# The softmax exponential of a flamingo attention kernel, in one piece of ScalarE or in eight with bias and accumulator

## Chip, cores and metric

One core of a Trainium2 chip. The metric is the device time of one launch in microseconds (us), the median of three runs. The profile is one execution on that core.

## What is computed

For 8 batches of 512 tokens of width 512: a gated cross attention on a context of 77 tokens plus one null key, then a gated linear layer chosen by a router. Cut to what matters here:

```python
q, k, v = heads(layer_norm(x) @ Wq), heads(context @ Wk), heads(context @ Wv)   # 16 heads of 64
k, v = concat(null_k, k), concat(null_v, v)                                     # 78 keys
sim  = einsum('bhid,bhjd->bhij', q * s, k * s)
attn = softmax(where(mask, sim, -max), axis=-1)
out  = layer_norm(einsum('bhij,bhjd->bhid', attn, v) @ Wout)
x = x + tanh(g_xattn) * out
x = x + tanh(g_ffn) * (layernorm(x) @ W[idx] + b[idx])
```

All of it is float32. The kernel gets the precision of the large products by splitting each operand in a high and a low part and adding three matmuls.

## The kernel before

The work is cut in units. A unit is one batch `b` and one pair of heads `u` (0 to 7), with index `g = 8 b + u`; there are 64. Each engine runs a function `slot(b, u)` once for every unit: batch 0 is written out, batches 1 to 6 are a loop of eight slots, batch 7 is written out, and three more slots (batch 8, units 0 to 2) drain what is in flight. The engines are programmed apart from each other, each has its own fixed order, and only semaphores join them (`when(engine, semaphore, count)` is a wait, L301).

Software pipelining spreads a unit over four slots. In slot g TensorE (the `slot` of `block.tensor`) does, in this order:

1. the query product of unit g in PSUM bank WORK (12 matmuls, helper `three`, L479 to L481);
2. eight transposes of the probabilities of unit g-2 (L596) into banks WORK+1 and WORK+2;
3. the output product of unit g-3 (12 matmuls, L479 to L481);
4. in some slots four transposes of `xin` or `zn` in bank WORK (L488, L540), then the first half of the scores of unit g, once `q_lo` is there;
5. `weigh_values` of unit g-2 (L562, four matmuls; the PV product below), which waits for both halves of `p_t` (semaphore `s_pt`);
6. in some slots transposes in bank WORK+2 and the linear layer of the batch before (units 5 to 7);
7. the second half of the scores, which goes in the same PSUM region as the first and so waits for VectorE's `unmask` of the first half (L1005, semaphore `s_masked`).

The softmax of unit g-1 is worked on in slot g. The tile is `prob[:, i, n, :]`: 128 tokens by 8 groups n (four token tiles, two heads) by 78 keys, 624 columns in all, in two buffers i. VectorE adds the mask while it moves the scores out of PSUM (L1005, two halves) and takes the maximum of each group at the end of the unit's own slot (`s_top`, L1094). In the next slot GpSimd subtracts it (L1196), ScalarE takes the exponential in place (L774), VectorE sums (L1039) and takes the reciprocal (L1042), and GpSimd multiplies (L1205). In the drain, where there is no unit of its own to work on, VectorE does both of GpSimd's steps (L1031, L1045).

ScalarE's order in a slot: `norm_z` in units 5 to 7 (L750); `q_hi` (L770); the exponential (L774); `keys_hi` in units 2 and 7 (L738, two instructions); the two copies of the turned probabilities of unit g-2 into `p_t` (L785); `norm_z` in unit 4; `y_out` of three tiles in unit 2 (L746); `xt_hi` or `zt_hi` (L676, L757); `o_hi` (L800), which waits for the PV product; more `xt_hi`, `zt_hi`, `y_out`.

VectorE's order in a slot: steps of the normalisations; `q_lo` (L1035); a wait for the exponential, the sum, the reciprocal; then `x1_stats`, `y_gain` (L960) and `x1` (L967) in some units, `keys_lo` in units 2 and 7 (L935), statistics of x; the first `unmask`; `xt_lo`, `zt_lo`, `o_lo` (L1081); the second `unmask`; the maximum. `q_lo` comes ahead of the wait for the exponential, and the first `unmask` behind it. The second wait of interest is `s_prob`: GpSimd's product of unit g-1 must be there for TensorE's transposes in slot g+1.

Of the kernel before, what the change touches and what calls it, by code (L numbers as in the profile page):

```python
# [26 lines left out]
ALU = mybir.AluOpType  # L27
ACT = mybir.ActivationFunctionType
AX = mybir.AxisListType
# [7 lines left out]
def flamingo_program(nc, x, ctx_t, mask, g_xattn, g_ffn, g_norm, null_kv, w_q, w_kv, w_out, g_out,  # L37
# [7 lines left out]
    TT = N // P  # L45
# [15 lines left out]
    def sb(name, shape, dt=F32):  # L61
        return stack.enter_context(nc.sbuf_tensor(name, shape, dt))

    def sem(name):
        return stack.enter_context(nc.semaphore(name))
# [5 lines left out]
    with stack:  # L71
# [14 lines left out]
        bias = sb("bias", [P, D])  # L86
# [22 lines left out]
        s_top = sb("s_top", [P, 2 * TT])  # L109
        s_sum = sb("s_sum", [P, 2 * TT])  # L110
# [24 lines left out]
        prob = sb("prob", [P, 2, 2 * TT, JN])  # L135
# [63 lines left out]
        s_exp = sem("s_exp")  # L199
# [10 lines left out]
        s_top_ok = sem("s_top_ok")  # L210
        s_sum_ok = sem("s_sum_ok")
        s_rcp_ok = sem("s_rcp_ok")
# [17 lines left out]
        s_sub = sem("s_sub")  # L230
# [62 lines left out]
        def spread(ap):  # L293

            return ap.rearrange("p (g o) -> p g o", o=1).to_broadcast([P, 2 * TT, JN])
# [5 lines left out]
        def when(engine, semaphore, count):  # L301

            if not isinstance(count, int) or count > 0:
                engine.wait_ge(semaphore, count)
# [20 lines left out]
        def has(b):  # L325

            if isinstance(b, int):
                return b < B, b + 1 < B, 0 < b < B
            return True, True, True

        def unit_back(b, u, lag):

            there = not isinstance(b, int) or 0 <= NU * b + u - lag < NU * B
            return there, (u - lag) % NU
# [328 lines left out]
        def _(act):  # L663
# [23 lines left out]
            def values_left(n, bank):  # L687
                m, rows = value_rows(n)
                if m >= 2:
                    act.wait_ge(s_v_out[m % 2], 16 * (m // 2))  # L690
                act.wait_ge(s_v_mm, n + 1)
                act.activation(v_st[0:rows, m % 2, 0:512], ps[0:rows, bank, :], ACT.Copy).then_inc(s_v_act, 1)
# [8 lines left out]
                           accum_out=route[:, 9, 0:1]).then_inc(s_ra, 1)  # L701
# [30 lines left out]
            def keys_hi(b, h):  # L732

                when(act, s_k_in[h], 16 * (b + 1))
                when(act, s_s_mm, 2 * (NU * (b - 1) + (h + 1) * HALF))
                for e in range(2):
                    rows = slice(DH * e, DH * (e + 1))
                    act.activation(k_bd[rows, 0, h * HALF:(h + 1) * HALF, JN * e:JN * e + J], k_raw[rows, h],  # L738
                                   ACT.Copy).then_inc(s_k_hi[h], 1)
# [8 lines left out]
            def norm_z(b, t):  # L748
                when(act, s_z_nmr, TT * (b - 1) + t + 1)
                act.activation(zn[:, t % 2, :], row[:, t, :], ACT.Identity, bias=z_nmr[:, t:t + 1],  # L750
                               scale=z_rstd[:, t:t + 1]).then_inc(s_zn, 1)
# [8 lines left out]
            def slot(b, u):  # L760
                cur, nxt, prev = has(b)
                g = b * NU + u
                sv, _ = unit_back(b, u, 1)
                pv, _ = unit_back(b, u, 2)
                if prev and u >= 5:
                    norm_z(b, u - 4)
                if cur:
                    when(act, s_s_mm, 2 * g)
                    when(act, s_q_mm, g + 1)
                    act.activation(q_hi[:], ps[:, WORK, :], ACT.Copy).then_inc(s_q_hi, 1)  # L770
                if sv:
                    when(act, s_sub, g)
                    i = (u - 1) % 2
                    act.activation(prob[:, i, :, :], prob[:, i, :, :], ACT.Exp).then_inc(s_exp, 1)  # L774
                if cur and u == 2:
                    keys_hi(b, 1)
                if nxt and u == NU - 1:
                    keys_hi(b + 1, 0)
                if isinstance(b, int) and b == 0 and u in V_LATE:
                    values_left(V_LATE[u][0], (V_LATE[u][0] - 4) % 4)  # L780
                if pv:
                    when(act, s_pv_mm, g - 2)
                    for e in range(2):
                        when(act, s_pt_mm, 2 * (g - 2) + e + 1)
                        act.activation(p_t[:, e, :], ps[0:JN, turned_bank(b, u) + e, :], ACT.Copy).then_inc(s_pt, 1)  # L785
                if prev and u == 4:
                    norm_z(b, 0)
                if prev and u == 2:
                    when(act, s_res_in, 16 * b)
                    for t in range(3):  # L790
                        y_out(b, t)
                for t in X_TURN_5.get(x_slot(b, u), []) if nxt else []:
                    x_hi(b + 1, t, WORK)
                if prev and u >= 5:
                    z_hi(b, u - 4, WORK)
                if pv:
                    if not last_unit(b, u, 2):
                        when(act, s_y_mm, TT * (g - 2))
                    when(act, s_pv_mm, g - 1)
                    act.activation(output_of(b, u, 2)[0][:], ps[:, WORK + 1, :], ACT.Copy).then_inc(s_o_hi, 1)  # L800
                for t in X_TURN_7.get(x_slot(b, u), []) if nxt else []:
                    x_hi(b + 1, t, WORK + 2)
                if prev and u == 4:
                    z_hi(b, 0, WORK + 2)
                if prev and u == 2:
                    y_out(b, 3)
                for n in splits_in(b, u):
                    if n == W_O + 2:
                        act.wait_ge(s_v_mm, 2 * VT)
                    split_hi(n)  # L810
# [13 lines left out]
        def _(dve):  # L824
# [184 lines left out]
            def slot(b, u):  # L1009
                cur, nxt, prev = has(b)  # L1010
                g = b * NU + u
                sv, _ = unit_back(b, u, 1)
# [13 lines left out]
                    x_norm(b + 1, t)  # L1026
                for t in X_STATS_A.get(x_slot(b, u), []) if nxt else []:
                    x_stats(b + 1, t)
                if sv and not cur:
                    dve.wait_ge(s_top_ok, g)  # L1030
                    dve.tensor_tensor(prob[:, (u - 1) % 2, :, :], prob[:, (u - 1) % 2, :, :], spread(s_top[:]),  # L1031
                                      ALU.subtract).then_inc(s_sub, 1)
                if cur:
                    when(dve, s_q_hi, g + 1)
                    dve.tensor_tensor(q_lo[:], ps[:, WORK, :], q_hi[:].bitcast(F32), ALU.subtract)\  # L1035
                        .then_inc(s_q_lo, 1)
                if sv:
                    when(dve, s_exp, g)
                    dve.tensor_reduce(s_sum[:], prob[:, (u - 1) % 2, :, :], AX.X, ALU.add).then_inc(s_sum_ok, 1)  # L1039
                    when(dve, s_sum_ok, g)  # L1040
                    when(dve, s_prob, g - 1)
                    dve.reciprocal(s_rcp[:], s_sum[:]).then_inc(s_rcp_ok, 1)  # L1042
                if sv and not cur:
# [47 lines left out]
                if cur:  # L1091
                    unmask(b, u, 1)
                    when(dve, s_masked, 2 * g + 2)
                    dve.tensor_reduce(s_top[:], prob[:, u % 2, :, :], AX.X, ALU.max).then_inc(s_top_ok, 1)  # L1094
                for n in splits_in(b, u):
                    split_lo(n)

            run(dve, slot)


# [5 lines left out]
            for t in (0, 2):  # L1106
                n = t + 1
# [46 lines left out]
        def _(pool):  # L1154
# [34 lines left out]
            def slot(b, u):  # L1189
                cur, nxt, prev = has(b)  # L1190
                g = b * NU + u
                sv, _ = unit_back(b, u, 1)
                i = (u - 1) % 2
                if sv and cur:
                    when(pool, s_top_ok, g)
                    pool.tensor_tensor(prob[:, i, :, :], prob[:, i, :, :], spread(s_top[:]), ALU.subtract)\  # L1196
                        .then_inc(s_sub, 1)
                if prev and u == 3:
                    when(pool, s_y_var, b)
                    pool.tensor_tensor(y_rstd[:], y_var[:], half_neg[:], ALU.pow).then_inc(s_y_rstd, 1)  # L1200
                if prev and u == 4:
                    z_power(b, 0)
                if sv and cur:
                    when(pool, s_rcp_ok, g)
                    pool.tensor_tensor(prob[:, i, :, :], prob[:, i, :, :], spread(s_rcp[:]), ALU.mult)\  # L1205
                        .then_inc(s_prob, 1)
                for t in {0: [0, 1], 1: [2, 3]}.get(x_slot(b, u), []) if nxt else []:
                    x_power(b + 1, t)
                if prev and u >= 4:
                    if u == 4 and not (isinstance(b, int) and b > 1):  # L1210
                        pool.wait_ge(s_bias, 1)
                    add_bias(b, u - 4)
                if prev and 4 <= u < 7:
                    z_power(b, u - 3)
# [48 lines left out]
```

## Time and profile before

| | |
|---|---|
| median of 3 runs | 755.5 us (755.33 to 755.79) |
| the profiled execution, first to last instruction | 754.3 us |
| TensorE busy | 734.3 us, 97% |
| VectorE busy | 542.8 us, 72% |
| ScalarE busy | 304.8 us, 40% |
| GpSimd busy | 269.2 us, 36% |

The busy shares are means over the whole program. The start (weights are loaded and split, keys and values computed) takes some 45 us, a batch in the loop 86 us, the drain with the last normalisation and linear layer some 40 us. A "releaser" behind a row is what ended the idle time before it. Busy time of a matmul row is not TensorE at its peak, since consecutive matmuls overlap in it.

### The profile page before, as it was taken

Reading aid. Unit: us, or ns where it says so; the run is one execution under the profiler, and the core shown is the slowest. Engines: PE = TensorE matmul, PEld = TensorE weight load, DVE = VectorE, ACT = ScalarE, POOL = GpSimd, SP = SyncE. Lnnn points to the kernel's source line nnn. Section 1 sums busy time; section 2 is a strip of 40 time slices with the busy share of each in tenths; the row PEclk is TensorE's granted clock in tenths of the full one; section 3 lists DMA queues with packets and bytes.
Section 4 is the critical chain, followed back from the end, with each engine's and each line's share of the span. In section 5 each row is a group of like instructions: output and inputs, shape, how many; then the busy total and the mean of one; then the engine's idle time right before and its main releaser. Section 6 shows DMA issues by size and latency. Waiting matters only on the chain.

```text
span 754.3 us, 11667 instructions
## 1 busy us (share of the span) xinstructions
PE 734.3 (97%) x3946; PEld 581.0 (77%) x3946; DVE 542.8 (72%) x1022; ACT 304.8 (40%) x524; POOL 269.2 (36%) x247
## 2 busy tenths in 40 slices
PE   5899999999999999999999999999999999999996
PEld 5887777777877787777777787778777778778765
DVE  4856877886579765887479865888569865587565
ACT  5634444543235442544335432544335423434331
POOL 2102434354233432344233533344333432244313
PEclk9999999999999999999999999999999999999999
DMA  7772340200122002100012002020020001000102
GB/s 225 241 248 100 102 148 18 68 16 24 42 72 64 8 28 83 47 34 22 28 74 76 5 31 83 17 63 22 14 83 25 0 36 64 29 0 16 70 5 79
DMA packets 29247, 45.50 MB, mean 60 GB/s; under 512 B 10641, under 2 KB 10657, under 8 KB 29225
## 3 DMA queue, kind: packets, MB, share of 16 engines
q1 hardware_dynamic: 28933, 44.87, 17.8%
q0 software_dynamic: 288, 0.35, 0.2%
q8 instruction: 13, 0.21, 0.1%
q14 instruction: 9, 0.07, 0.0%
q10 hardware_dynamic: 4, 0.00, 0.0%
HBM read 31.77 MB, written 13.43 MB: 60 GB/s over the span
## 4 chain that ended last, share of the span: by engine, by line
PE 92%; DVE 3%; ACT 2%; DMA 1%; issue 1%; POOL 0%; SPq 0%; ACTq 0%; DVEq 0%
PE ps L479 25%; PE ps L481 24%; PE ps L480 24%; PE ps L562 8%; PE ps L596 7%; PE ps L488 2%; PE ps L540 2%; DMA stage<-in_L_xattn_Wkv 1%; DVE row L967 0%; DVE row L960 0%; DVE y_stat L1104 0%; POOL prob L1196 0%; ACT p_t L785 0%; DVE z_stat L972 0%; ACT o_hi L800 0%
## 5 line engine op out<-in xcount | busy, mean ns | idle before, releaser
L1196 POOL TENSOR_TENSOR prob<-prob,s_top 128x624 f32<-128x624 f32 x63 | 93.3, 1481 | 295.7 <-DVE s_top L1094 295.7
L1205 POOL TENSOR_TENSOR prob<-prob,s_rcp 128x624 f32<-128x624 f32 x63 | 82.8, 1314 | 126.6 <-DVE s_rcp L1042 126.6
L770 ACT ACTIVATE q_hi<-ps 128x512 fp32r<-128x512 f32 x64 | 38.1, 596 | 164.2 <-PE ps L481 164.2
L479 PE MATMUL ps<-wo_hi,o_hi 128*128 128x512 f32 x252 | 104.3, 414 | 0.0
L479 PE MATMUL ps<-xt_hi,wq_hi 128*128 (+1 forms) x256 | 103.0, 402 | 0.0
L481 PE MATMUL ps<-xt_lo,wq_hi 128*128 (+1 forms) x256 | 100.5, 392 | 0.0
L480 PE MATMUL ps<-xt_hi,wq_lo 128*128 (+1 forms) x256 | 100.0, 390 | 0.0
L481 PE MATMUL ps<-wo_lo,o_hi 128*128 128x512 f32 x252 | 99.5, 395 | 0.0
L480 PE MATMUL ps<-wo_hi,o_lo 128*128 128x512 f32 x252 | 99.5, 395 | 0.0
L1005 DVE TENSOR_TENSOR prob<-ps,mask_bias 128x312 f32<-128x312 f32 x128 | 61.1, 477 | 38.0 <-PE ps L481 37.7
L1081 DVE TENSOR_TENSOR o_lo<-ps,o_hi 128x512 fp32r<-128x512 f32 x63 | 43.5, 690 | 42.6 <-ACT o_hi L800 42.6
L479 PE MATMUL ps<-k_bd,q_hi 128*128 128x156 f32 x256 | 72.2, 282 | 0.2 <-DVE prob L1005 0.2
L800 ACT ACTIVATE o_hi<-ps 128x512 fp32r<-128x512 f32 x63 | 37.7, 599 | 84.5 <-PE ps L562 84.5
L481 PE MATMUL ps<-k_bd,q_hi 128*128 128x156 f32 x256 | 70.5, 275 | 0.0
L480 PE MATMUL ps<-k_bd,q_lo 128*128 128x156 f32 x256 | 70.4, 275 | 0.0
L562 PE MATMUL ps<-p_t,v_sb 78*64 78x512 f32 x256 | 69.0, 617 | 1.4 <-ACT p_t L785 1.4
L785 ACT ACTIVATE p_t<-ps 78x512 f32<-78x512 f32 x128 | 68.3, 584 | 0.3
L596 PE MATMUL ps<-ident,prob 128*78 128x128 f32 x512 | 66.3, 272 | 1.0 <-DVE prob L1005 1.0
L750 ACT ACTIVATE zn<-row,z_nmr,z_rstd 128x512 f32<-128x512 f32 x32 | 25.9, 815 | 100.6 <-DVE z_nmr L989 100.6
L1035 DVE TENSOR_TENSOR q_lo<-ps,q_hi 128x512 fp32r<-128x512 f32 x64 | 43.9, 686 | 31.0 <-ACT q_hi L770 30.2
L596 PEld LDWEIGHTS ps<-ident,prob 128*78 128x78 f32 x512 | 56.6, 117 | 11.4 <-DVE prob L1005 1.2
L479 PEld LDWEIGHTS ps<-k_bd,q_hi 128*128 128x128 f32 x256 | 48.7, 190 | 18.8 <-DVE prob L1005 16.5
(129 smaller groups left out, 1508.1 us busy)
## 6 DMA issues: line engine op xcount, KB each, us to landing
xin<-in_x SPq DMA_DIRECT2D x32, 256.0 KB, 3.1
x_res<-in_x SPq DMA_DIRECT2D x8, 1024.0 KB, 5.1
out<-row SPq DMA_DIRECT2D x30, 256.0 KB, 2.0
stage<-in_L_xattn_Wkv SPq DMA_DIRECT2D x6, 512.0 KB, 6.5
k_dram<-k_st SPq DMA_DIRECT2D x8, 308.0 KB, 4.6
k_raw<-k_dram SPq DMA_DIRECT2D x16, 154.0 KB, 2.7
v_sb<-v_dram SPq DMA_DIRECT2D x16, 154.0 KB
stage<-in_L_xattn_Wq SPq DMA_DIRECT2D x4, 512.0 KB, 4.8
```

Of the source, the lines that this page charges most:

```text
L479: pe.matmul(out_ap, a_hi, b_hi, start=(first and n == 0), stop=False)
L480: pe.matmul(out_ap, a_lo, b_hi, start=False, stop=False)
L481: mm = pe.matmul(out_ap, a_hi, b_lo, start=False, stop=(last and n == len(terms) - 1))
L562: mm = pe.matmul(ps[DH * e:DH * (e + 1), WORK + 1, :], v_sb[:, cols], p_t[:, e, :], start=True, stop=True)
L596: mm = pe.transpose(ps[0:JN, turned_bank(b, u) + e, t * P:(t + 1) * P], prob[:, u % 2, 2 * t + e, :], ident[:])
L770: act.activation(q_hi[:], ps[:, WORK, :], ACT.Copy).then_inc(s_q_hi, 1)
L785: act.activation(p_t[:, e, :], ps[0:JN, turned_bank(b, u) + e, :], ACT.Copy).then_inc(s_pt, 1)
L1005: dve.tensor_tensor(prob[:, u % 2, 4 * half:4 * half + 4, :], psum_scores, mask_bias[:, bass.ds(b, 1), :].to_broadcast([P, 4, JN]), ALU.ad ...
L1035: dve.tensor_tensor(q_lo[:], ps[:, WORK, :], q_hi[:].bitcast(F32), ALU.subtract)\
L1081: dve.tensor_tensor(lo[:], ps[:, WORK + 1, :], hi[:].bitcast(F32), ALU.subtract)\
L1196: pool.tensor_tensor(prob[:, i, :, :], prob[:, i, :, :], spread(s_top[:]), ALU.subtract)\
L1205: pool.tensor_tensor(prob[:, i, :, :], prob[:, i, :, :], spread(s_rcp[:]), ALU.mult)\
```

## The change

ScalarE no longer waits for GpSimd's subtraction but for the maximum itself (and for the reciprocal of the unit before, since it now writes `s_sum`, which that reads). It takes the exponential in eight instructions, one for each group of 78 columns, each with the negated maximum of its group as bias and with the sum of the group from the accumulator (`accum_out`). VectorE's maximum is stored negated. GpSimd's subtraction, VectorE's in the drain, and VectorE's sum are left out. Nothing else is moved.

```diff
@@ block.scalar, slot @@
                 if sv:
-                    when(act, s_sub, g)
+                    when(act, s_top_ok, g)
+                    when(act, s_rcp_ok, g - 1)
                     i = (u - 1) % 2
-                    act.activation(prob[:, i, :, :], prob[:, i, :, :], ACT.Exp).then_inc(s_exp, 1)
+                    for n in range(2 * TT):
+                        e = act.activation(prob[:, i, n, :], prob[:, i, n, :], ACT.Exp, bias=s_top[:, n:n + 1],
+                                           accum_out=s_sum[:, n:n + 1])
+                    e.then_inc(s_exp, 1)
@@ block.vector, slot @@
-                if sv and not cur:
-                    dve.wait_ge(s_top_ok, g)
-                    dve.tensor_tensor(prob[:, (u - 1) % 2, :, :], prob[:, (u - 1) % 2, :, :], spread(s_top[:]),
-                                      ALU.subtract).then_inc(s_sub, 1)
...
                 if sv:
                     when(dve, s_exp, g)
-                    dve.tensor_reduce(s_sum[:], prob[:, (u - 1) % 2, :, :], AX.X, ALU.add).then_inc(s_sum_ok, 1)
-                    when(dve, s_sum_ok, g)
                     when(dve, s_prob, g - 1)
                     dve.reciprocal(s_rcp[:], s_sum[:]).then_inc(s_rcp_ok, 1)
...
-                    dve.tensor_reduce(s_top[:], prob[:, u % 2, :, :], AX.X, ALU.max).then_inc(s_top_ok, 1)
+                    dve.tensor_reduce(s_top[:], prob[:, u % 2, :, :], AX.X, ALU.max, negate=True)\
+                        .then_inc(s_top_ok, 1)
@@ block.gpsimd, slot @@
-                if sv and cur:
-                    when(pool, s_top_ok, g)
-                    pool.tensor_tensor(prob[:, i, :, :], prob[:, i, :, :], spread(s_top[:]), ALU.subtract)\
-                        .then_inc(s_sub, 1)
```

## Rows read from the trace of the kernel before

**Rows 1.** The page's chain that ended last, and the engines' shares of it.

```profile
PE 92%; DVE 3%; ACT 2%; DMA 1%; issue 1%; POOL 0%; SPq 0%; ACTq 0%; DVEq 0%
```

**Rows 2.** Windows: one batch of the loop; busy us (instructions), granted clock, DMA.

```profile
236.00:322.00 86.00, 86.00 (x467) 67.68 (x466) 63.98 (x122) 34.44 (x61) 32.89 (x30) 1.00 0.14 45
```

**Rows 3.** Waits: engine, line, waited for: us in total, times, longest.

```profile
PE ps L562 <- ACT p_t L785: 1.4, 2, 0.9
```

**Rows 4.** Groups by form, ScalarE: out<-in, shape, count | busy us, mean ns | idle.

```profile
L750 ACT ACTIVATE zn<-row,z_nmr,z_rstd 128x512 f32<-128x512 f32 x32 | 25.9, 815 | 100.6 <-DVE z_nmr L989 100.6
```

**Rows 5.** Timeline of the router's exponential: start, duration (us), instruction.

```profile
18.49 0.30 ACT L700 ACTIVATE route<-route 1x8 f32<-1x8 f32 x1
18.69 0.18 ACT L700 ACTIVATION_READ_ACCUMULATOR route<-route 1x1 f32 x1
```

**Rows 6.** Timeline, ScalarE, units 1, 2, 3, 4, 7 and the next unit 0.

```profile
303.38 0.73 ACT L774 ACTIVATE prob<-prob 128x624 f32<-128x624 f32 x1
304.02 1.06 ACT L785 ACTIVATE p_t<-ps 78x512 f32<-78x512 f32 x2
...
313.52 0.73 ACT L774 ACTIVATE prob<-prob 128x624 f32<-128x624 f32 x1 [0.34 <-POOL prob L1196]
314.16 0.93 ACT L738 ACTIVATE k_bd<-k_raw 64x308 fp32r<-64x308 f32 x2
...
322.60 0.72 ACT L774 ACTIVATE prob<-prob 128x624 f32<-128x624 f32 x1
...
331.77 0.72 ACT L774 ACTIVATE prob<-prob 128x624 f32<-128x624 f32 x1
...
365.40 0.72 ACT L774 ACTIVATE prob<-prob 128x624 f32<-128x624 f32 x1
...
380.48 0.73 ACT L774 ACTIVATE prob<-prob 128x624 f32<-128x624 f32 x1
```

**Rows 7.** Timeline, TensorE, the PV products of the same six units.

```profile
307.48 1.08 PE L562 MATMUL ps<-p_t,v_sb 78*64 78x512 f32 x4
...
316.78 1.08 PE L562 MATMUL ps<-p_t,v_sb 78*64 78x512 f32 x4
...
326.54 1.08 PE L562 MATMUL ps<-p_t,v_sb 78*64 78x512 f32 x4
...
335.46 1.08 PE L562 MATMUL ps<-p_t,v_sb 78*64 78x512 f32 x4
...
369.53 1.08 PE L562 MATMUL ps<-p_t,v_sb 78*64 78x512 f32 x4
...
384.04 1.08 PE L562 MATMUL ps<-p_t,v_sb 78*64 78x512 f32 x4
```

**Rows 8.** Timeline, VectorE: unit 3, and `x1` (L967) of unit 4.

```profile
324.50 0.20 DVE L1042 RECIPROCAL s_rcp<-s_sum 128x8 f32<-128x8 f32 x1
...
325.43 1.53 DVE L967 SCALAR_TENSOR_TENSOR row<-row,y_rstd,x_res 128x512 f32<-128x512 f32 x1
326.88 0.47 DVE L1005 TENSOR_TENSOR prob<-ps,mask_bias 128x312 f32<-128x312 f32 x1
...
332.24 0.75 DVE L967 SCALAR_TENSOR_TENSOR row<-row,y_rstd,x_res 128x512 f32<-128x512 f32 x1
```

**Rows 9.** Timeline of unit 3, TensorE: the scores behind the first unmask.

```profile
327.55 0.34 PE L479 MATMUL ps<-k_bd,q_hi 128*128 128x156 f32 x1
```

**Rows 10.** Timeline of unit 3, GpSimd.

```profile
324.79 1.63 POOL L1205 TENSOR_TENSOR prob<-prob,s_rcp 128x624 f32<-128x624 f32 x1 [0.55 <-DVE s_rcp L1042]
```

**Rows 11.** Timeline, TensorE: the first PV product of all, and the first of the drain.

```profile
68.74 1.08 PE L562 MATMUL ps<-p_t,v_sb 78*64 78x512 f32 x4 [0.53 <-ACT p_t L785]
...
718.29 1.08 PE L562 MATMUL ps<-p_t,v_sb 78*64 78x512 f32 x4
```

**Rows 12.** Timeline of the drain's first slot, VectorE and ScalarE.

```profile
715.33 0.81 DVE L1031 TENSOR_TENSOR prob<-prob,s_top 128x624 f32<-128x624 f32 x1
...
716.18 0.73 ACT L774 ACTIVATE prob<-prob 128x624 f32<-128x624 f32 x1 [2.83 <-DVE prob L1031]
```

## The prediction, made before the changed kernel was run

> **What bounds the kernel now.** I read the chain that ended last first: TensorE holds 92% of it [rows 1]. The table of windows then says whether that is dense: in one batch of the loop TensorE is busy for all of the 86.00 us, at a granted clock of 1.00, while ScalarE has 34.44 and GpSimd 32.89 [rows 2]. TensorE's waits are few; for `p_t` it waits twice in the whole span, 1.4 us [rows 3]. So in the 64 slots no other engine's work costs anything, and taking work from GpSimd and VectorE brings nothing there. What can change the time is a wait that comes newly before a matmul. I therefore read the timeline of one batch, and note for each unit how long what stands behind the exponential lies ready before TensorE comes for it.
>
> The neighbour that matters is on ScalarE itself. Its queue is in order, and behind the exponential stand the two copies of `p_t` of the unit before, for which the PV product waits. In unit 1 the exponential starts at 303.38, the copies start 0.64 later and take 1.06 [rows 6], so they end at 305.08; the PV product starts at 307.48 [rows 7]. The cover is 2.4 us, and a longer exponential eats it.
>
> **The price of a piece.** The nearest row for a piece is the router's exponential, which has the same bias pointer and the accumulator: 0.30 us for 8 columns, and behind it a second instruction of 0.18 us, the read of the accumulator [rows 5]. With two other rows, 624 columns and no pointer in 0.73 us [rows 6] and 512 columns and two pointers (bias and scale) in 0.815 us [rows 4], there are three rows for three unknowns: 0.20 us fixed, 0.09 a pointer, 0.84 ns a column. A piece of 78 columns is then 0.20 + 0.09 + 0.07 = 0.36. The read starts 0.20 after its exponential, thus 0.10 before that ends [rows 5]; the copies of `p_t` likewise start 0.09 before the old exponential ends [rows 6]. With both overlaps a pair costs 0.36 + 0.18 - 0.19 = 0.35 to 0.36 us, and eight pairs T = 2.85 us from the first start to the start of the copies, where it was 0.64. Bounds: below, reads wholly hidden, 8 x 0.26 = 2.1; above, no overlap anywhere, 8 x 0.54 = 4.3; between, only the read's overlap with its own exponential, 8 x 0.445 = 3.55. I take 2.85, since each row that shows a successor on this queue in the 128-row shapes shows the overlap.
>
> The Trainium skill (ScalarE: Activation LUTs, What ACT_TABLE_LOAD costs) gives an ACTIVATE with a pointer bias as 280 ns + 0.833 ns a column and an overlap of 93 ns between neighbours, so 0.345 us for such a piece; with it the batch below would be some 0.5 us cheaper. The trace agrees within 0.02 us on the piece.
>
> **The cost, unit by unit.** The PV product can start at (start of the exponential) + T + 1.06 + 0.10 for the signal, 4.01 later; with `keys_hi` between (0.93, [rows 6]) 4.95 later. Against that stand the starts of rows 7 less those of rows 6; in unit 2 the exponential no longer waits for GpSimd and starts 0.34 sooner, at 313.18.
> - unit 0: 384.04 - 380.48 = 3.56, so TensorE waits 0.45
> - unit 1: 4.10, nothing; units 5 and 6 have the same distance
> - unit 2: 316.78 - 313.18 = 3.60 against 4.95, 1.35
> - unit 3: 326.54 - 322.60 = 3.94, 0.07; but see VectorE
> - unit 4: 335.46 - 331.77 = 3.69, 0.32
> - unit 7: 369.53 - 365.40 = 4.13 against 4.95, 0.82
>
> **VectorE's queue.** The reciprocal waits for the last accumulator, and behind it stand the statistics, `keys_lo` and the first `unmask`, for which the second half of the scores waits. The reciprocal would start at the exponential's start + 3.0; the sum of 0.8 is gone from before it. In unit 3 it stood at 324.50, 1.90 after the exponential's start, so it comes 1.1 later. There `unmask` ended at 327.35 [rows 8] and the scores began at 327.55 [rows 9]; that leaves 0.2, so TensorE waits 0.9 in place of 0.07. In the other units the statistics behind the reciprocal are shorter, or the linear layer stands before the scores, and the wait for PV covers it. In unit 3 part of the chain is `x1` at 1.53 us where the same instruction in unit 4 takes 0.75 [rows 8]: it ends as GpSimd's product, 324.79 to 326.42, has ended [rows 10]. The product moves along with the reciprocal, so I let it stay at 1.53.
>
> The Trainium skill (SBUF — State Buffer, section SBUF: two separate sides) says that VectorE and GpSimd lock one pair of ports and the loser blocks for the whole instruction; that fits these rows. By it, a slightly other order in unit 3 would give `x1` its 0.75 us back.
>
> The sum for a batch: 0.45 + 1.35 + 0.9 + 0.32 + 0.82 = 3.85 us; seven batches 27. In batch 0 there is no cover at all in unit 2, where TensorE waits for `p_t` already [rows 11]: 2.85 - 0.64 = 2.2; its units 3, 5 and 7 have distances like units 0 and 7 here, 0.4, 0.4 and 1.4: 4.4 in all. In the drain the subtraction of 0.81 before the exponential falls away [rows 12], so it starts at 715.36 in place of 716.18; PV could start at 715.36 + 4.01 = 719.37 against 718.29 [rows 11]: 1.1. Together 27 + 4.4 + 1.1 = 32.5 us. GpSimd's 63 subtractions and VectorE's 64 sums are worth nothing, being beside TensorE; the only gain on the path is the 0.8 in the drain, already in the 1.1. GpSimd's product starts some 1 to 1.5 us later than now and its reader, the transposes of the next slot, comes some 6 us after today's end of it: covered, and if that cover were gone it would cost what it overshoots. The new wait for the old reciprocal is met a slot earlier. The profiled execution of 754.3 becomes 786.8; it stands 1.2 under the median of 755.5, so the forecast is 788.
>
> **The rivals.**
> - *The pieces cost more.* If the next piece doesn't start before the read is over, T = 3.55: distances of 4.7 and 5.65 are needed, all eight units wait (1.15, 0.6, 2.05, 1.6, 1.0, 0.6, 0.6, 1.5 = 9.1 a batch), with batch 0 (8.5) and the drain (1.8) 74 us, 830 us. With no overlap at all (T = 4.3) some 15 a batch, 878 us. For it: the router's read has no ACTIVATE behind it, only a table load. Against it: the overlaps at every other pair. 0.17, of which 0.05 lies above 832.
> - *The reads are hidden*, or the pieces run closer than their durations say: T = 2.1, only unit 2 (0.6) and bits of units 3 and 7 remain, 764 us. Chance 0.10. Also within the likeliest case's range: `x1` unblocked, 0.8 a batch less, 782.
> - *Not slower.* The new chain (eight pieces, `keys_hi`, `p_t`) fits in the tightest cover, that of unit 2: 3.60 - 0.93 - 1.16 = 1.5 us for T, 0.19 a pair. Under that TensorE stays dense and the drain's 0.81, less what T exceeds 0.64 by, remains: 755 us give or take 0.5. It would need pieces at half the 0.36 of the row. 0.04: same 0.02, faster 0.02.
> - *The clock.* New gaps of about 1 us in TensorE's stream might lower its granted clock. The page shows full clock through a batch without gaps, so it can't refute it. An estimate: a twentieth to a tenth of the span at half of full clock would take twice its time, 38 to 75 us more; 826 to 863 us. 0.05, of which 0.01 beyond the range.
>
> **How the numbers follow.** The likeliest case, T between 2.7 and 3.1, spans 780 to 800 us and has 0.64; its number is 788. The range leaves out the hidden reads and what is not slower (0.14) and the far ends above (0.06): 772 to 832. Faster means by over 0.2%, about 1.5 us, which is what a measurement of this kernel can tell from none; likewise slower: faster 0.02, same 0.02, slower 0.96.
>
> **What would show it.** ScalarE: pairs of ACTIVATE and accumulator read, 512 each, at a pitch of 0.35 us, and busy time up from 305 to some 450 or more. TensorE: new waits on `p_t` at L562 in units 0, 2, 4 and 7, none or nearly none in 1, 5 and 6, and a wait for `unmask` (L1005) at L479 in unit 3; a batch of 90 us in place of 86. VectorE: longer waits for `prob` L774 before the reciprocal. A pitch under 0.25 or over 0.42, or a wait for `prob` at the transposes (GpSimd's product late), would make the forecast wrong.

## The result: slower, as forecast, by 28.7 us in the profile

The median rose from 755.6 us to 784.6 us (783.26 to 788.16), of four executions each; ratio 1.038, 95% interval 1.0347 to 1.0413. The forecast was 788, range 772 to 832. The profiled execution has 783.0 us from first to last instruction, against 754.3 before.

The page of the changed kernel: busy us (share of the span) and instructions, and the chain that ended last. It answers to [rows 1].

```profile
PE 739.9 (94%) x3946; PEld 582.9 (74%) x3946; DVE 484.6 (62%) x957; ACT 432.8 (55%) x1484; POOL 173.8 (22%) x184
...
PE 67%; ACT 21%; issue 7%; DVE 3%; DMA 1%; SPq 0%; ACTq 0%; POOL 0%; DVEq 0%
```

VectorE lost 58 us of work and GpSimd 95, and the program is longer: neither was what TensorE waited for. ScalarE gained 128 us of work and 21% of the chain. The windows of 86 us in the loop show what is missing in TensorE's stream, where [rows 2] had 86.00 of 86:

```profile
236.00:322.00 86.00, 83.17 (x449) 64.95 (x448) 53.96 (x109) 49.59 (x179) 21.17 (x21) 1.00 0.12 41
```

ScalarE's groups by form: one line for the pieces, one for the second instruction of each.

```profile
L776 ACT ACTIVATE prob<-prob,s_top 128x78 f32<-128x78 f32 x512 | 176.4, 349 | 2.3 <-DVE s_top L1092 2.0
L776 ACT ACTIVATION_READ_ACCUMULATOR prob<-prob,s_top 128x1 f32 x512 | 97.0, 190 | 0.0
```

Their timeline in one unit (unit 0 of batch 3; start, duration), the first two pairs, the last one and the copies of `p_t` behind them, to compare with [rows 6]:

```profile
306.05 0.36 ACT L776 ACTIVATE prob<-prob,s_top 128x78 f32<-128x78 f32 x1
306.31 0.19 ACT L776 ACTIVATION_READ_ACCUMULATOR prob<-prob,s_top 128x1 f32 x1
306.41 0.34 ACT L776 ACTIVATE prob<-prob,s_top 128x78 f32<-128x78 f32 x1
306.66 0.19 ACT L776 ACTIVATION_READ_ACCUMULATOR prob<-prob,s_top 128x1 f32 x1
...
308.47 0.34 ACT L776 ACTIVATE prob<-prob,s_top 128x78 f32<-128x78 f32 x1
308.72 0.19 ACT L776 ACTIVATION_READ_ACCUMULATOR prob<-prob,s_top 128x1 f32 x1
308.81 1.05 ACT L789 ACTIVATE p_t<-ps 78x512 f32<-78x512 f32 x2
```

Each instruction starts 0.09 to 0.10 us before the last one ends, the read as well as the exponential behind it. T, the time from the start of the first piece to the start of the copies, is 308.81 - 306.05 = 2.76 us, 0.345 a pair, where one instruction had 0.64. TensorE's waits for it, from the table of waits and from the timelines of units 0, 2, 3 and 7 (in brackets the idle time before):

```profile
PE ps L562 <- ACT p_t L789: 19.3, 28, 2.3
...
PE ps L479 <- DVE prob L1009: 5.1, 7, 0.8
```

```profile
309.92 1.08 PE L562 MATMUL ps<-p_t,v_sb 78*64 78x512 f32 x4 [0.24 <-ACT p_t L789]
...
329.83 1.08 PE L562 MATMUL ps<-p_t,v_sb 78*64 78x512 f32 x4 [1.15 <-ACT p_t L789]
...
341.39 0.34 PE L479 MATMUL ps<-k_bd,q_hi 128*128 128x156 f32 x1 [0.71 <-DVE prob L1009]
...
384.25 1.08 PE L562 MATMUL ps<-p_t,v_sb 78*64 78x512 f32 x4 [0.63 <-ACT p_t L789]
```

Matmul ends are modelled, so I take what a unit costs from the distance of one `q_hi` (L770) to the next, which follows TensorE. In us, for one batch of the loop:

| kernel | u0 | u1 | u2 | u3 | u4 | u5 | u6 | u7 | batch |
|---|---|---|---|---|---|---|---|---|---|
| before | 8.91 | 9.74 | 9.33 | 9.36 | 9.34 | 12.13 | 12.15 | 14.96 | 85.92 |
| changed | 9.26 | 9.74 | 10.55 | 10.15 | 9.51 | 12.13 | 12.16 | 15.66 | 89.16 |
| difference | 0.35 | 0 | 1.22 | 0.79 | 0.17 | 0 | 0 | 0.70 | 3.24 |
| forecast | 0.45 | 0 | 1.35 | 0.9 | 0.32 | 0 | 0 | 0.82 | 3.85 |

Where the 28.7 us are: six batches of the loop 19.5 (3.25 each), batch 7 3.25 up to the start of its last unit, batch 0 4.7 (78.72 against 74.01), the rest from there to the end 1.0, the start 0.3.

### The profile page after: what moved, and what is told of

Read it like the earlier page. It is cut to its first block, busy times and chain, and to the rows that moved or that the text cites. A ratio compares the mean times of both kernels' runs of the same rounds, so it can differ in the third digit from the quotient of the medians.

```text
span 783.0 us, 12562 instructions
## 1 busy us (share of the span) xinstructions
PE 739.9 (94%) x3946; PEld 582.9 (74%) x3946; DVE 484.6 (62%) x957; ACT 432.8 (55%) x1484; POOL 173.8 (22%) x184
## 4 chain that ended last, share of the span: by engine, by line
PE 67%; ACT 21%; issue 7%; DVE 3%; DMA 1%; SPq 0%; ACTq 0%; POOL 0%; DVEq 0%
PE ps L479 19%; PE ps L481 18%; PE ps L480 18%; ACT prob L776 13%; PE ps L562 8%; ACT p_t L789 5%; PE ps L596 3%; PE ps L488 2%; DMA stage<-in_L_xattn_Wkv 1%; PE ps L540 1%; ACT k_bd L738 1%; DVE row L971 0%; DVE prob L1009 0%; ACT xt_hi L676 0%; DVE row L964 0%
## 5 line engine op out<-in xcount | busy, mean ns | idle before, releaser
L1200 POOL TENSOR_TENSOR prob<-prob,s_rcp 128x624 f32<-128x624 f32 x63 | 80.4, 1275 | 469.8 <-DVE s_rcp L1040 469.8
L776 ACT ACTIVATE prob<-prob,s_top 128x78 f32<-128x78 f32 x512 | 176.4, 349 | 2.3 <-DVE s_top L1092 2.0
L770 ACT ACTIVATE q_hi<-ps 128x512 fp32r<-128x512 f32 x64 | 38.1, 596 | 169.6 <-PE ps L481 169.6
L776 ACT ACTIVATION_READ_ACCUMULATOR prob<-prob,s_top 128x1 f32 x512 | 97.0, 190 | 0.0
L1040 DVE RECIPROCAL s_rcp<-s_sum 128x8 f32<-128x8 f32 x64 | 13.0, 203 | 126.0 <-ACT prob L776 126.0
```

The lines of the kernel that those rows point to most:

```text
L776: e = act.activation(prob[:, i, n, :], prob[:, i, n, :], ACT.Exp, bias=s_top[:, n:n + 1], accum_out=s_sum[:, n:n + 1])
```

## The experiments

The theory: T stands in two queues. On ScalarE the copies of `p_t` are behind it; on VectorE the first `unmask` is behind the wait for it. Nothing else of the change costs or brings anything. The first rival is that only ScalarE's queue counts; the second that the 512 pairs, or what the change takes off the other engines, have an effect of their own. All ratios below are to the kernel before on the same chip.

**e1_bias_only: the pieces without the accumulator.**

```diff
-                        e = act.activation(prob[:, i, n, :], prob[:, i, n, :], ACT.Exp, bias=s_top[:, n:n + 1],
-                                           accum_out=s_sum[:, n:n + 1])
+                        e = act.activation(prob[:, i, n, :], prob[:, i, n, :], ACT.Exp, bias=s_top[:, n:n + 1])
...
                     when(dve, s_exp, g)
+                    dve.tensor_reduce(s_sum[:], prob[:, (u - 1) % 2, :, :], AX.X, ALU.add).then_inc(s_sum_ok, 1)
+                    when(dve, s_sum_ok, g)
```

> The changed kernel, with the eight pieces and the negated maximum as bias, but without the accumulator: VectorE sums as before. Theory (two queues: ScalarE's copies of p_t and VectorE's first unmask both stand behind the pieces): the pitch of a piece falls from 0.344 to 0.26 us, T from 2.76 to 2.1; the PV product waits only in unit 2 (some 0.5 us), but VectorE's sum of 0.8 is back in front of the unmask, so waits of 0.5 and 1.2 us appear in units 0 and 3; a batch of 88 to 89 us, median 775 to 780. Rival (only ScalarE's queue counts): only unit 2 is left, a batch of 86.6, median 761 to 765.

Measured: 771.8 us, ratio 1.021 (1.0166 to 1.0248), a batch of 87.73. ScalarE's timeline in one unit, and TensorE's waits:

```profile
300.63 2.12 ACT L776 ACTIVATE prob<-prob,s_top 128x78 f32<-128x78 f32 x8
302.65 1.05 ACT L788 ACTIVATE p_t<-ps 78x512 f32<-78x512 f32 x2
```

```profile
PE ps L479 <- DVE prob L1008: 8.9, 15, 1.3
...
PE ps L562 <- ACT p_t L788: 5.7, 10, 1.6
```

T is 2.02, 0.25 a piece, so a read adds 0.09. The pattern is the theory's: waits for `p_t` shrink, waits for the unmask grow, in unit 0 (+0.46) and unit 3 (+0.88), against a forecast of 0.5 and 1.2; unit 2 has +0.48. The batch was put too high by some 0.8 us: the three waits that I had named make 88.1 and not 88 to 89, and measured they are 1.8 us in place of 2.2, 0.3 of it in unit 3. Over seven batches that is most of why the median lies below the 775 I had given. 771.8 lies 7 us above the upper end of the 761 to 765 that I had given for ScalarE's queue alone.

**e2_reciprocal_late: VectorE's queue alone is freed.**

```diff
-                if sv:
+                if sv and not cur:
                     when(dve, s_exp, g)
                     when(dve, s_prob, g - 1)
                     dve.reciprocal(s_rcp[:], s_sum[:]).then_inc(s_rcp_ok, 1)
...
                     unmask(b, u, 0)
+                    if sv:
+                        when(dve, s_exp, g)
+                        when(dve, s_prob, g - 1)
+                        dve.reciprocal(s_rcp[:], s_sum[:]).then_inc(s_rcp_ok, 1)
```

> The changed kernel with one move on VectorE: its wait for the exponential and the reciprocal stand behind the first unmask. Theory (two queues): the wait of 0.7 us for the unmask in unit 3 goes, the waits for p_t stay (0.3, 1.2, 0.2, 0.7 in units 0, 2, 4, 7): a batch of 88.4 us, median 777 to 780. If VectorE's queue carried more of the loss than the copies of p_t, the median falls under 770. If GpSimd's product, now later still, comes too late for the powers behind it (z_rstd in unit 4), a wait for zn appears and the median stays at 784.

Measured: 780.2 us, at the upper end of what I had expected, ratio 1.031 (1.0279 to 1.0343), a batch of 88.38. Unit 3 is back at 9.36, the other units keep their waits (9.23, 10.55, 9.51, 15.66 in units 0, 2, 4, 7). VectorE and GpSimd in unit 3, first the changed kernel, then this one:

```profile
339.40 1.53 DVE L971 SCALAR_TENSOR_TENSOR row<-row,y_rstd,x_res 128x512 f32<-128x512 f32 x1
340.86 0.47 DVE L1009 TENSOR_TENSOR prob<-ps,mask_bias 128x312 f32<-128x312 f32 x1
...
338.76 1.62 POOL L1200 TENSOR_TENSOR prob<-prob,s_rcp 128x624 f32<-128x624 f32 x1 [1.48 <-DVE s_rcp L1040]
```

```profile
335.53 0.75 DVE L971 SCALAR_TENSOR_TENSOR row<-row,y_rstd,x_res 128x512 f32<-128x512 f32 x1
337.68 0.48 DVE L1009 TENSOR_TENSOR prob<-ps,mask_bias 128x312 f32<-128x312 f32 x1 [1.40 <-PE ps L481]
...
338.35 1.23 POOL L1204 TENSOR_TENSOR prob<-prob,s_rcp 128x624 f32<-128x624 f32 x1 [3.11 <-DVE s_rcp L1071]
```

Once GpSimd's product no longer runs beside `x1`, that takes 0.75 us in place of 1.53, and the unmask has 1.40 us to spare. The Trainium skill (SBUF — State Buffer, section SBUF: two separate sides) describes the pair of ports that VectorE and GpSimd share as an exclusive lock, for which the loser waits. The trace agrees so far as that `x1` of the changed kernel ends at 340.93, 0.55 us after GpSimd's product (340.38); the product is slowed too, 1.62 against 1.23 us. GpSimd's powers, now later, delay nothing.

**e3_copies_first: ScalarE's queue alone is freed.**

```diff
                     act.activation(q_hi[:], ps[:, WORK, :], ACT.Copy).then_inc(s_q_hi, 1)
+                if pv:
+                    when(act, s_pv_mm, g - 2)
+                    for e in range(2):
+                        when(act, s_pt_mm, 2 * (g - 2) + e + 1)
+                        act.activation(p_t[:, e, :], ps[0:JN, turned_bank(b, u) + e, :], ACT.Copy).then_inc(s_pt, 1)
                 if sv:
                     when(act, s_top_ok, g)
...
-                if pv:
...
```

> The changed kernel with one move on ScalarE: the two copies of p_t stand ahead of the eight pieces, nothing else is moved. Theory (two queues): no wait for p_t is left at the PV product, but the pieces end 1.0 us later, and the first unmask with them: waits for the unmask of some 1.0, 0.7, 1.6, 1.7, 0.6 us in units 0 to 4, a batch of 91 to 92 us, median 790 to 803, slower than the changed kernel. Rival (only ScalarE's queue counts): a batch of 86.0 to 86.8, median 755 to 762.

Measured: 830.8 us, ratio 1.097 (1.0921 to 1.1011). The rival that only ScalarE's queue counts falls: the waits for `p_t` are gone but one, and the program is 46 us longer than the changed kernel. TensorE's waits:

```profile
PE ps L479 <- DVE prob L1009: 35.2, 23, 2.3
...
PE ps L479 <- DVE o_lo L1079: 4.4, 6, 0.7
...
PE ps L562 <- ACT p_t L775: 0.9, 1, 0.9
```

But the size was missed, 831 against at most 803. Two things make it up. The slots at full clock are 10.24, 10.33, 10.97, 11.10, 9.87, 12.15, 12.15 and 15.96 us, 6.9 over the 85.9 of before where my five waits make 5.6; the excess is mainly unit 7 (+1.0, I had nothing). There `keys_lo` begins only after the pieces, runs beside two operations of GpSimd, and takes 2.99 us for the pair in place of 1.9 before (L935):

```profile
309.06 1.23 POOL L1200 TENSOR_TENSOR prob<-prob,s_rcp 128x624 f32<-128x624 f32 x1 [9.16 <-DVE s_rcp L1040]
309.13 2.99 DVE L939 TENSOR_TENSOR k_bd<-k_raw,k_bd 64x308 fp32r<-64x308 f32 x2 [0.15 <-ACT k_bd L738]
...
310.25 1.53 POOL L1166 TENSOR_TENSOR row<-row,bias 128x512 f32<-128x512 f32 x1
```

It was as slow in the changed kernel, where it starts 1.0 us sooner in the slot; in e2, where the reciprocal and with it GpSimd's product come later, the pair takes 0.98 us. Unit 7, first the changed kernel, then e2:

```profile
382.65 2.96 DVE L939 TENSOR_TENSOR k_bd<-k_raw,k_bd 64x308 fp32r<-64x308 f32 x2 [0.15 <-ACT k_bd L738]
```

```profile
291.44 0.98 DVE L939 TENSOR_TENSOR k_bd<-k_raw,k_bd 64x308 fp32r<-64x308 f32 x2 [2.41 <-ACT k_bd L738]
```

So in e3 the slow pair only ends 1.0 us later, and `o_lo` behind it with it, for which TensorE now waits (the 4.4 us above).

And in some batches the same slots are 1.6 us longer, with a stretch at the lower clock (unit 0: 11.84 against 10.24; unit 2: 12.57 against 10.97; unit 3: 12.70 against 11.10); by the mean granted clock of 0.966 some 56 of the 829.6 us lie at half clock, which costs up to 28 us (an estimate; by the mean of 0.995 it is 4 us in the changed kernel). The windows of the first and second half of one unit 3, in the second of which TensorE had waited 1.68 us for the unmask:

```profile
352.00:358.00 6.00, 5.64 (x34) 4.10 (x31) 3.63 (x11) 5.09 (x21) 2.32 (x2) 1.00 0.16 42
...
358.00:364.60 6.60, 5.28 (x20) 4.22 (x21) 6.00 (x11) 0.35 (x1) 1.31 (x2) 0.74 0.03 12
```

**e4_copies_first_reciprocal_late: both queues are freed.** The edits of e2 and e3, and `keys_hi` ahead of the pieces:

```diff
+                if cur and u == 2:
+                    keys_hi(b, 1)
+                if nxt and u == NU - 1:
+                    keys_hi(b + 1, 0)
                 if sv:
                     when(act, s_top_ok, g)
```

> The changed kernel with both moves, and keys_hi ahead of the pieces too. Theory (two queues, and nothing else): both covers are restored, a batch of 86.0 to 86.5 us, median 754 to 761, no more than the kernel before. What could be left is unit 2, where y_out and o_hi now stand behind the pieces (up to 0.5 us). Rival (the 512 pairs cost something beside these two queues, such as the clock or the fetching of instructions): well over 765.

Measured: 755.87 us against 755.86 before, ratio 1.0004 (0.9987 to 1.0022). The window of 86 us in the loop, and of TensorE's waits the longest and the only one for `p_t`:

```profile
236.00:322.00 86.00, 86.00 (x466) 67.68 (x465) 53.07 (x114) 49.94 (x180) 20.41 (x21) 1.00 0.13 44
```

```profile
PE ps L479 <- DVE wk_lo L882: 7.7, 1, 7.7
...
PE ps L562 <- ACT p_t L775: 0.9, 1, 0.9
```

The first is the start of the program, the other the drain. A batch is 85.92 us again, slot by slot as before, with all 512 pairs in it. So the whole loss sits in those two queues, and the second rival falls. TensorE is dense again, so in this order the change is free in the loop, and nothing is left there that it could bring. Of the moves alone, e2 helps little (4 us) and e3 harms; together, with `keys_hi` ahead of the pieces as a third, they give back all 29 us. No run has the first two without the third, so what `keys_hi` alone is worth is not shown.

**e5_subtraction_left_out** (kernel before; output changed as the expectation says):

```diff
-                if sv and cur:
-                    when(pool, s_top_ok, g)
-                    pool.tensor_tensor(prob[:, i, :, :], prob[:, i, :, :], spread(s_top[:]), ALU.subtract)\
-                        .then_inc(s_sub, 1)
...
-                    when(act, s_sub, g)
+                    when(act, s_top_ok, g)
```

> The kernel before, with the subtraction of the maximum left out on GpSimd and, in the drain, on VectorE (the computation is changed: the exponential is taken of the scores themselves). The subtraction lies beside TensorE in 63 of 64 units: median 754.5 to 755.9, no change that can be told; a gain of up to 0.8 us from the drain. If GpSimd's work or its locking of VectorE mattered, several us less.

Measured: 755.3 us, ratio 0.9991 (0.9974 to 1.0008). The 93.3 us that the page of before puts down to L1196 are worth nothing that can be measured.

**e6_before_with_both_moves** (control for e4): the moves of e4 on the kernel before; the part that differs:

```diff
                     unmask(b, u, 0)
+                    if sv:
+                        when(dve, s_exp, g)
+                        dve.tensor_reduce(s_sum[:], prob[:, (u - 1) % 2, :, :], AX.X, ALU.add).then_inc(s_sum_ok, 1)
+                        when(dve, s_sum_ok, g)
+                        when(dve, s_prob, g - 1)
+                        dve.reciprocal(s_rcp[:], s_sum[:]).then_inc(s_rcp_ok, 1)
```

> The kernel before, with the two moves of e4_copies_first_reciprocal_late and nothing of the change: copies of p_t and keys_hi ahead of the one exponential, sum and reciprocal behind the first unmask. Control for that run. Where the covers were there already the moves bring nothing: 754.5 to 756. If the moves alone brought some us, e4 would hide a remaining cost of the change of that size.

Measured: 760.4 us, ratio 1.0073 (1.0058 to 1.0087); I had expected no change. A batch is 86.70, 0.78 more, in units 1 (+0.25) and 3 (+0.53); unit 4's slot is 1.4 longer and unit 5's as much shorter, since only `q_hi`, behind a later `norm_z`, is moved there. VectorE in unit 3, and the matmul that waits:

```profile
328.04 0.79 DVE L1072 TENSOR_REDUCE s_sum<-prob 128x8 f32<-128x624 f32 x1
...
329.00 0.69 DVE L859 TENSOR_TENSOR xt_lo<-ps,xt_hi 128x512 f32 x1
```

```profile
329.75 0.50 PE L479 MATMUL ps<-xt_hi,wq_hi 128*128 x1 [0.30 <-DVE xt_lo L859]
```

The sum now stands in front of `xt_lo`, which TensorE needs for the next query product. So in this order the change does bring something: e4 is 4.5 us faster than e6 (755.9 to 760.4), and the rows point to the sum of 0.8 us; e4 with the sum alone put back was not run. That isn't seen against the kernel before, whose order has a place for the sum that is free.

**e7_filler_on_scalar** (kernel before, whole, with a long ScalarE step):

```diff
                     act.activation(prob[:, i, :, :], prob[:, i, :, :], ACT.Exp).then_inc(s_exp, 1)
+                    when(act, s_fill, g - 1)
+                    for n in range(4):
+                        act.activation(pad[:, n, :].rearrange("p (a n) -> p a n", a=4),
+                                       ident[:].rearrange("p (a n) -> p a n", a=1).to_broadcast([P, 4, P]), ACT.Copy)
+                    act.activation(pad[:, 4, 0:78], ident[:, 0:78], ACT.Copy).then_inc(s_fill, 1)
```

> The kernel before, whole, with five useless copies on ScalarE behind the exponential (four of 512 columns, one of 78), so that the time from its start to the copies of p_t is 2.8 us in place of 0.64, while the signal to VectorE still comes with the exponential. Theory (the copies of p_t behind a long step are what costs): the same waits for p_t as in e2_reciprocal_late, none for the unmask in unit 3: a batch of 88.4 us, median 777 to 783. Rival (the bias pointers, the accumulator reads or the work that the change takes off the other engines have a part of their own): away from e2's 780 by more than 3 us.

Measured: 801.9 us, ratio 1.062 (1.0601 to 1.064), so by the mark set beforehand the rival had a point. The timeline says which. T came out at 2.87, and GpSimd's subtraction still held the exponential back in units 2 and 5:

```profile
314.56 0.73 ACT L777 ACTIVATE prob<-prob 128x624 f32<-128x624 f32 x1
315.19 2.18 ACT L780 ACTIVATE pad<-ident 128x512 bf16<-128x512 f32 x4
317.27 0.25 ACT L782 ACTIVATE pad<-ident 128x78 bf16<-128x78 f32 x1
317.43 1.06 ACT L793 ACTIVATE p_t<-ps 78x512 f32<-78x512 f32 x2
...
333.95 0.73 ACT L777 ACTIVATE prob<-prob 128x624 f32<-128x624 f32 x1 [0.34 <-POOL prob L1204]
...
364.19 0.73 ACT L777 ACTIVATE prob<-prob 128x624 f32<-128x624 f32 x1 [0.44 <-POOL prob L1204]
```

A batch was 89.67 where it had no stretch at the lower clock, 1.3 over e2; 0.11 of T in four waiting units and 0.34 and 0.4 in units 2 and 5 are 1.2 of it. Seven such batches make some 9 of the 22 us over e2. The rest lies in batch 0 (85.56 against 78.73) and in slots with a stretch at the lower clock: unit 2 takes 12.70 in place of 11.12 in three batches of the loop, and the mean granted clock is 0.985 against 0.993 in e2.

**e9_filler_no_subtraction** settles that:

```diff
-                    when(act, s_sub, g)
+                    when(act, s_top_ok, g)
...
-                        act.activation(pad[:, n, :].rearrange("p (a n) -> p a n", a=4),
-                                       ident[:].rearrange("p (a n) -> p a n", a=1).to_broadcast([P, 4, P]), ACT.Copy)
+                        act.activation(pad[:, n, 0:480].rearrange("p (a n) -> p a n", a=4),
+                                       ident[:, 0:120].rearrange("p (a n) -> p a n", a=1).to_broadcast([P, 4, 120]), ACT.Copy)
```

> As e7_filler_on_scalar, with two corrections: the subtraction of the maximum is left out (the computation is changed by that: the exponential is of the scores themselves), so the exponential no longer waits for GpSimd in units 2 and 5, and the four copies have 480 columns, so that T is 2.76 us as in the changed kernel. If those two were all that made e7 longer than e2_reciprocal_late, the two now agree slot by slot: a batch of 88.4 us (e7 had 89.67), median 777 to 783. If something else of the filler was in it, the batch stays over 89.

Measured: 781.6 us, ratio 1.033 (1.0299 to 1.0354), a batch of 88.32 with slots of 9.23, 9.74, 10.55, 9.36, 9.51, 12.12, 12.15 and 15.66, each within 0.06 of e2's in the loop. Useless copies of the same length cost what the pieces cost: no price of the bias pointers and accumulators beyond their time is seen here.

**e8 and e10: the one slot with the largest wait.** In unit 2 of batch 0 the changed kernel has a slot of 14.22 us where the kernel before has 10.55. Its PV product, and the windows on both sides:

```profile
70.83 1.08 PE L562 MATMUL ps<-p_t,v_sb 78*64 78x512 f32 x4 [2.32 <-ACT p_t L789]
```

```profile
66.00:71.00 5.00, 2.68 (x21) 2.22 (x21) 2.74 (x5) 4.72 (x19) 1.23 (x1) 1.00 0.12 47
71.00:76.00 5.00, 5.00 (x18) 3.11 (x17) 0.44 (x2) 1.65 (x2) 0.00 (x0) 0.66 0.01 3
```

e8 puts the copies ahead of the pieces in this unit alone; e10 has `keys_hi` ahead and the reciprocal late in it too.

```diff
+                if isinstance(b, int) and g == 2:
+                    when(act, s_pv_mm, g - 2)
+                    for e in range(2):
+                        when(act, s_pt_mm, 2 * (g - 2) + e + 1)
+                        act.activation(p_t[:, e, :], ps[0:JN, turned_bank(b, u) + e, :], ACT.Copy).then_inc(s_pt, 1)
```

> The changed kernel, with the copies of p_t ahead of the pieces in unit 2 of batch 0 alone. The changed kernel waits there 2.3 us and TensorE's granted clock is at its lower level for 3.4 us right behind. If that drop belongs to the wait, both go: clock 1.00 through 60 to 120 us, and the median 3 to 4 us lower, 780.5 to 782. If the drop comes by itself at that point of the program, it stays and the median is 782 to 783.5.

> The changed kernel with both moves, and keys_hi ahead of the pieces, in unit 2 of batch 0 alone. In e8 the wait of 2.3 us for p_t there was only traded for one of 2.3 us for the unmask. Theory: now neither is left, and that slot takes 10.6 us as before in place of 14.2: of the 3.6 us, 2.1 are the wait and 1.5 the granted clock's lower level behind it. Median 780.5 to 782.8. If the lower level comes whatever the waits, the slot is 12 us.

Measured: e8 784.0 us (ratio 1.038, 1.0367 to 1.0397), above both ranges that I had given; e10 782.0 us (1.034, 1.0303 to 1.0379), as expected. In e8 the wait was only traded, as in e3; in e10 the slot takes 10.45 us and the granted clock is 1.00. The matmul that waits in e8, from its timeline, and the second window in e10:

```profile
72.45 0.34 PE L479 MATMUL ps<-k_bd,q_hi 128*128 128x156 f32 x1 [2.28 <-DVE prob L1014]
```

```profile
71.00:76.00 5.00, 5.00 (x27) 4.18 (x26) 4.70 (x9) 3.70 (x14) 1.14 (x1) 1.00 0.53 125
```

e8 had a wait of the same length and in its profiled execution no fall of the clock; its slot took 13.01 us. So a wait of 2.3 us can stand without the fall, and whether it causes it where both occur isn't settled. The medians are too close for their scatter to decide it. That the slot's whole 3.7 us go with the wait is what e10's profile shows.

## Why the prediction held, and where its terms were off

- *What bounds the kernel.* TensorE in 64 slots; e5 shows GpSimd's subtraction to be worth nothing, e4 that a good order of the queues gives a tie.
- *The price of a piece.* 349 ns against 0.36 forecast, the read 190 ns, both overlaps there; T 2.76 against 2.85. The rival without the read's overlap (T 3.55) and the one with hidden reads (T 2.1) are out; without reads T is 2.02 (e1), 0.2525 a piece. An estimate from the figures of the Trainium skill (ScalarE: Activation LUTs, What ACT_TABLE_LOAD costs) is 0.345 us less 0.093 of overlap, 0.252 a piece; e1 agrees. ScalarE's busy time is 433 us where I had named 450 or more.
- *Unit by unit.* The signs and the order are right in all eight. Unit 5 was read too generously: its distance is not that of unit 1 (4.10) but 3.58 (345.23 less 341.65), since its exponential waits 0.45 us for GpSimd. Without that wait it is 4.03 against the 4.01 needed, so that its "nothing" held by a hair. The term that was mis-sized is the batch, 3.85 against 3.24: 0.09 of T in five units is 0.45 of the 0.6, the rest is 0.01 to 0.06 in each. Seven batches make 4.3 us, which is the gap from the forecast 32.5 to the measured 28.7, with small terms of the other sign.
- *Unit 3, VectorE's queue.* 0.79 against 0.9; `x1` stayed locked at 1.53 as assumed. e2 shows the mechanism by undoing it.
- *Batch 0.* 4.7 against 4.4, but not by the terms given: unit 2 lost 3.7, of which only 2.2 were forecast, since 3.4 us at half clock follow (the window's 0.66 over 5 us); unit 7 lost 0.96 against 1.4, and unit 1 was 0.33 faster than before, which I hadn't seen. The errors cancel.
- *The drain.* 1.0 against 1.1.
- *The sum of VectorE is worth nothing.* True in the order of the kernel before. Behind the pieces it would have cost (e1's unit 3), and in e4's order its absence seems to be worth 4.5 us (e6, by its rows). The sentence was too general.
- *The clock as a rival*, put as a large loss with 0.05, happened on a small scale in the changed kernel (one stretch in batch 0) and on a large one in e3.
- *The not-slower rival* needed T under 1.5. It was the right question with too narrow an answer: e4 is not slower at T 2.76, because the order was changed and not T.

## What to carry to other kernels

Before a step on an in-order queue is made longer, list what stands behind it on its own engine and what stands behind the wait for it on the others, and measure the cover of each at its reader; an engine at 40% load can still be the one that costs. When both queues are short of cover, freeing one alone may make things worse: move the urgent short work ahead of the long step, and the wait for the long step behind whatever isn't its consumer. A split into n pieces costs n fixed parts: here eight pieces and eight reads are 2.76 us for what one instruction did in 0.64, and taking two passes from two other engines buys nothing while neither is waited for.

## What the runs showed of the hardware beyond that

- The accumulator read costs 190 ns by its duration but 0.09 us in the stream (0.345 a pair, 0.2525 without it), as it overlaps on both sides.
- The granted clock fell to its lower level (1.2 GHz) for short stretches behind gaps in TensorE's stream; a slot of e3 with such a stretch is 1.6 us longer than the same slot without. The kernel before has one too, in its start (0.83 over 20 to 30 us). Batch 0 of the changed kernel had one, its loop none, and e3 many: its mean granted clock is 0.966 against 0.995. The executions of one kernel differ in it: the changed kernel's had 783.26 us at a mean clock of 0.998 and 788.16 at 0.991, which is most of its scatter. The length of a wait doesn't tell: behind waits of 1.25 us (unit 0) and 1.68 us (unit 3) in the loop of e3 the clock fell in some batches and not in others, behind one of 1.13 us in batch 7 of e2 it fell, and behind 1.15 us in every batch of the changed kernel's loop it didn't. What decides it stays open.
- VectorE's operations with two inputs in SBUF took two to three times as long beside GpSimd's (1.53 against 0.75 us for `x1`; for the `keys_lo` pair 0.98 with GpSimd idle, 1.9 where it runs beside one product for the most part, 2.96 to 2.99 beside two operations), and only the order of the queues decided whether that was on the path.
